# Expert 0's columns built on chip by one-hot products, in a fused attention and mixture-of-experts kernel

## The edit

Expert 0's transposed columns come no longer from a gather. Each token's rank for expert 0 becomes a one-hot row over the 288 slots (`first_slots`); ACT also writes the normalised rows as high parts (`normalise_high`), DVE their low parts (`rows_low`), and PE multiplies rows by one-hots (`columns`), high and low apart, 32 products in all. Expert 0's low weights are made in PSUM by identity times weights minus high weights (`low_parts`) and copied by ACT. The lists (`place`, `one_hots`, `token_ids`) and the gathers, expert 1's first, go beside expert 0's products. The load of expert 2's weights is issued earlier, `hid` has five buffers for three, and most of the idle products that only keep the clock up (`keep_clock_up`) are gone.

```diff
--- before
+++ after
 def _(sp):
             load_expert(0)
             load_expert(1)
+            sp.wait_ge(w_lo_ready, NP)
+            load_expert(2)
             for g in range(NG):
...
-            sp.wait_ge(gathered[0][2], 16)
-            for e in range(2, E):
+            for e in range(3, E):
                 sp.wait_ge(w_lo_ready, NP * (e - 1))
                 load_expert(e)
 def _(pe):
-            pe.wait_ge(searched, 1)
-            keep_clock_up(11, XNT[0])
+            def low_parts():
+                pe.wait_ge(raw_loaded[0], 16 * LOADS)
+                pe.wait_ge(minus_ready, 1)
+                pe.wait_ge(sim_copied, B)
+                pe.wait_ge(signs_counted, TPB * len(passes))
+                for n, (c0, c1) in enumerate(LOW_CHUNKS):       # 8 chunks of up to 512 columns
+                    if n >= 6:
+                        pe.wait_ge(low_read, n - 5)
+                    out = ps[:, LOW_BANKS[n], 0:c1 - c0]
+                    nc.tensor.matmul(out, ident[:], raw[0][:, c0:c1], start=True, stop=False)
+                    pe.wait_ge(w_hi_ready, 1 + max(i for i in range(NP) if PIECES[i][0] < c1))
+                    nc.tensor.matmul(out, minus_ident[:], w_hi[0][:, c0:c1], start=False, stop=True).then_inc(low_done, 1)
...
+            low_parts()
             pe.wait_ge(missed_ready, 1)
...
+            def columns(g):
+                for banks, rows, ready, done in ((COLS_HI, xn_hi, xn_hi_ready, columns_hi),
+                                                 (COLS_LO, xn_lo, xn_lo_ready, columns_lo)):
+                    for r in range(TPG):
+                        j = g * TPG + r
+                        pe.wait_ge(slots_ready, j + 1)
+                        pe.wait_ge(ready, j + 1)
+                        for k in range(KC):
+                            last = nc.tensor.matmul(ps[:, banks[k], 0:CAP], rows[:, j, k * P:(k + 1) * P],
+                                                    slot_hot[g][:, r, :], start=(j == 0), stop=(j == NT - 1))
...
+            columns(0)
+            ranks(1)
+            keep_clock_up(6, GB[0])
+            columns(1)
             pe.wait_ge(missed_seen, 1)
-            token_ids(0)
-            ranks(1)
-            token_ids(1)
...
-            keep_clock_up(10, GB[1])
-            pe.wait_ge(xnt_ready, B)
-            pe.wait_ge(lists_ready, 1)
-            x_transpose(0)
-            keep_clock_up(3, GB[1])
-            pe.wait_ge(extras_ready, 1)
-            for e in range(E):
+            gate_up(0, 0)
+            gate_up(0, 1)
+            gate_up(0, 2)
+            token_ids(0)
+            gate_up(0, 3)
+            gate_up(0, 4)
+            token_ids(1)
+            gate_up(0, 5)
+            pe.wait_ge(lists_ready, 2)
+            down_transposed(0, range(NB - 2))
+            pe.wait_ge(x_ready, 1)
+            x_transpose(1)
+            down_transposed(0, range(NB - 2, NB))
+            for e in range(1, E):
                 for i in range(NB):
                     gate_up(e, i)
 def _(act):
             for i in range(len(PIECES)):
                 nc.scalar.activation(piece(w_hi[0], i), piece(raw[0], i), ACT.Copy).then_inc(w_hi_ready, 1)
+            def low_part(n):
+                act.wait_ge(low_done, n + 1)
+                c0, c1 = LOW_CHUNKS[n]
+                nc.scalar.copy(w_lo[0][:, c0:c1], ps[:, LOW_BANKS[n], 0:c1 - c0]).then_inc(low_read, 1)
+            low_part(0)
+            low_part(1)
             act.wait_ge(ln1_ready, 2)
             for j in range(NT):
+                if j in (2, 4, 5, 6, 7):
+                    low_part({2: 2, 4: 3, 5: 4, 6: 5, 7: 6}[j])
                 nc.scalar.activation(xs[:, j, :], xs[:, j, :], ACT.Identity, ...)
+            low_part(7)
...
+            act.sem_inc(w_lo_ready, NP)
...
+            def normalise_high(b):      # as normalise, into xn_hi (fp32r)
...
             probabilities(0)
+            normalise_high(0)
             sum_turned(2)
+            normalise_high(1)
             sum_turned(3)
+            normalise_high(2)
             normalise(2)
+            normalise_high(3)
             normalise(3)
             probabilities(1)
 def _(dve):
+            def first_slots(g):
+                dve.wait_ge(rank_done, g + 1)
+                j = slice(g * TPG, (g + 1) * TPG)
+                ranks_of = ps[:, LOG[g], RANK_AT:RANK_AT + TPG * E].rearrange("p (r e) -> p r e", e=E)
+                step(nc.vector.scalar_tensor_tensor(slot_of[:, j], ranks_of[:, :, 0], 1.0, picked[:, j, 0],
+                                                    ALU.add, ALU.mult))
+                for r in range(TPG):
+                    nc.vector.tensor_scalar(slot_hot[g][:, r, :], iota_slot[:], slot_of[:, g * TPG + r:g * TPG + r + 1],
+                                            None, ALU.is_equal).then_inc(slots_ready, 1)
+            def rows_low(g):
+                j = slice(g * TPG, (g + 1) * TPG)
+                dve.wait_ge(xn_ready, (g + 1) * TPG)
+                dve.wait_ge(xn_hi_ready, (g + 1) * TPG)
+                nc.vector.tensor_tensor(xn_lo[:, j, :], xn[:, j, 0:H], xn_hi[:, j, :].bitcast(F32), ALU.subtract)\
+                  .then_inc(xn_lo_ready, TPG)
...
             residual(3)
+            first_slots(0)
+            rows_low(0)
+            pick(1)
+            first_slots(1)
+            rows_low(1)
+            x_lo(0)
             place(0)                    # now without its one-hot tables: they are one_hots(g)
-            pick(1)
+            hidden(0, 0)
+            one_hots(0)
+            hidden(0, 1)
             place(1)
+            hidden(0, 2)
+            h_low(0, 0)
+            one_hots(1)
+            hidden(0, 3)
...
+            h_low(0, 1)
+            hidden(0, 4)
+            h_low(0, 2)
+            hidden(0, 5)
+            for i in range(3, NB):
+                h_low(0, i)
             for i in range(len(GU_PIECES)):
-                w_low(0, i)
-            x_lo(0)
+                w_low(1, i)
+            x_lo(1)
...
-            for e in range(E):
+            for e in range(1, E):
                 hidden(e, 0)
 def _(pool):
-            for e in range(XG_SLOTS):
+            for e in (1, 0, 2):
                 gather(e)
```

More of the change, by code:

```diff
@@ L52 @@
 REST_AT = GU_COLS + (FB - 1) * H
+LOW_CHUNKS = [(c, min(c + 512, REST_AT)) for c in range(0, REST_AT, 512)]
+LOW_BANKS = [3, 0, 1, 2, 4, 5, 3, 0, 1]
 W_COLS = REST_AT + H
@@ L77 @@
 PROJ = [4, 5, 6, 7]
-XNT, LOG, IDS = [4, 5], [6, 0], 7
+XNT, LOG, IDS, MISSED = [4, 5], [6, 7], 4, 7
+COLS_HI, COLS_LO = [4, 5], [2, 3]
 RANK_AT = TPG * E
@@ L88 @@
 EXTRAS = 16
+HIDS = 5
 def block_rows(i):
@@ L151, in xattn_moe_kernel @@
         missed_any = sb("missed_any", [P, 1], I32)
-        work1 = sb("work1", [P, N], F32)
+        work1 = work[:, 0, :]
         top1 = sb("top1", [P, 8], F32)
@@ L179, in xattn_moe_kernel @@
         ones_f = sb("ones_f", [P, P], F32)
+        minus_ident = sb("minus_ident", [P, P], F32R)
         earlier = sb("earlier", [P, P], F16)
@@ L201, in xattn_moe_kernel @@
         minus_lo = sb("minus_lo", [P, 2 * TPG], F16)
-        first_of = sb("first_of", [P, 2, TPG], F32)
+        first_of = sb("first_of", [P, NG, 2, TPG], F32)
         hi_at = sb("hi_at", [P, 2 * TPG], F16)
@@ L222, in xattn_moe_kernel @@
         att_room, sim_room, xs_room = (t[:].rearrange("p j n -> p (j n)") for t in (att, sim, xs))
+        xn_hi, xn_lo = (w[1][:, 0:NT * H].rearrange("p (j h) -> p j h", h=H) for w in (w_hi, w_lo))
+        slot_hot = [w[1][:, NT * H:NT * H + TPG * CAP].rearrange("p (r s) -> p r s", s=CAP) for w in (w_hi, w_lo)]
+        slot_of = sb("slot_of", [P, NT], F32)
+        iota_slot = sb("iota_slot", [P, CAP], F16)
         silu = [att_room[:, i * CAP:(i + 1) * CAP] for i in range(2)]
-        hid = [att_room[:, (2 + i) * CAP:(3 + i) * CAP] for i in range(3)]
+        hid = [att_room[:, (2 + i) * CAP:(3 + i) * CAP] for i in range(HIDS)]
         h_hi = sb("h_hi", [P, NB * CAP + P - CAP_REST], F32R)
@@ L246, in xattn_moe_kernel @@
         padded = sem("padded")
+        xn_hi_ready, xn_lo_ready, slots_ready = sem("xn_hi_ready"), sem("xn_lo_ready"), sem("slots_ready")
+        columns_hi, columns_lo = sem("columns_hi"), sem("columns_lo")
         raw_loaded = [sem(f"raw_loaded{i}") for i in range(2)]
@@ L266, in xattn_moe_kernel @@
         sim_done, sim_copied, sig_ready = sem("sim_done"), sem("sim_copied"), sem("sig_ready")
[L267 removed]
+        sim_stats = sem("sim_stats")
         deviation_ready = sem("deviation_ready")
@@ L412, in _ @@
             last.then_inc(router_summed, 1)
-            pe.wait_ge(searched, 1)
-            keep_clock_up(11, XNT[0])
+            def low_parts():
[10 more added lines that the diff above has]
+                    nc.tensor.matmul(out, minus_ident[:], w_hi[0][:, c0:c1], start=False, stop=True).then_inc(low_done, 1)
+                pe.wait_ge(low_read, 3)
+                out, rest = ps[0:REST, LOW_BANKS[-1], 0:H], slice(REST_AT, W_COLS)
```

(98 more changed lines are left out.)

25 lines of the change are left out of this document (13 added, 12 removed).

## The program it belongs to

```python
# attention part, 4 batches of 256 tokens; h = ctx_512 (4,256,64), adj = layernorm(x)
sim = einsum('bhnd,bhmd->bnm', Q, K) / (sqrt(d) * H)
threshold = top_k(sim, 76)[0][:, :, -1:]
A = sigmoid(sim) * (sim >= threshold)
x = x + (1 - gamma) * adj + gamma * (A + A.T) / 2
# mixture of experts on xf = layernorm(x), 1024 tokens of 256; E = 8, F = 688, top 2
logits = xf @ router_w.T
top_v, top_i = top_k(logits, 2)
combine = sum(one_hot(top_i, E) * softmax(top_v)[..., None], axis=1)
y = einsum('etf,ehf->eth', silu(xf @ gate_w[e].T) * (xf @ up_w[e].T), down_w)
out = x + einsum('te,eth->th', combine, y)
```

## The kernel as it stood

| | |
|---|---|
| median of 3 runs | 197.63 us (196.89 to 198.41) |
| profiled execution's own time | 197.37 us |
| its span | 195.7 us |
| PE busy | 160.2 us (82%) |
| DVE busy | 146.8 us (75%) |
| ACT busy | 106.3 us (54%) |
| POOL busy | 85.6 us (44%) |
| chain that ended last | PE 65%, DVE 21%, POOL 3%, issue 3%, DMA 3% |
| mean granted clock of PE | 0.913 of full |

### Profiler output for the unedited kernel

One profiled execution on the slowest core, in us unless ns is written; L12 is line 12 of the kernel. 1 busy time (PEld: TensorE's weight loads), 2 busy tenths in 40 slices (PEclk: granted clock), 3 DMA queues, 4 the chain that ended last, 5 costly groups with the idle time before them and its releaser, 6 DMA issues.

```text
span 195.7 us, 3347 instructions
## 1 busy us (share of the span) xinstructions
PE 160.2 (82%) x1155; PEld 154.3 (79%) x1155; DVE 146.8 (75%) x420; ACT 106.3 (54%) x227; POOL 85.6 (44%) x96
## 2 busy tenths in 40 slices
PE   6940007999639699999999999999999999999930
PEld 5830007899639599999999999999999999999920
DVE  5599999887978299679769769769859859955410
ACT  2076999015530177477577577577587487444100
POOL 8150050025506760006826836836835835526260
PEclk9995555999856999999999999999999999999996
DMA  3899200003361359194397298298398221304040
GB/s 88 270 372 361 84 2 0 0 5 107 111 219 40 83 161 331 44 339 123 42 318 207 31 299 241 24 295 246 36 272 264 30 62 17 39 0 59 0 53 0
DMA packets 18498, 25.81 MB, mean 132 GB/s; under 512 B 6832, under 2 KB 12464, under 8 KB 18480
## 3 DMA queue, kind: packets, MB, share of 16 engines
q1 hardware_dynamic: 14464, 20.38, 30.5%
q0 software_dynamic: 3856, 5.06, 15.7%
q10 hardware_dynamic: 160, 0.15, 0.3%
HBM read 21.35 MB, written 4.49 MB: 132 GB/s over the span
## 4 chain that ended last, share of the span: by engine, by line
PE 65%; DVE 21%; POOL 3%; issue 3%; DMA 3%; ACT 0%; ACTq 0%; DVEq 0%; POOLq 0%
PE ps L552 17%; PE ps L511 12%; PE ps L517 12%; PE ps L512 12%; PE ps L501 3%; PE ps L562 2%; POOL out L1268 2%; DVE work L854 2%; DVE work L859 2%; DMA xg<-xn_rows,gather_ids 1%; PE ps L382 1%; DMA ctx_sb<-in_ctxT 1%; PE ps L423 1%; DVE stats_sim L794 1%; DVE stats L804 1%
## 5 line engine op out<-in xcount | busy, mean ns | idle before, releaser
L1268 POOL DMA_INDIRECT out<-y,scatter_ids x24 | 39.5, 1646 | 55.2 <-DVE y L1107 50.1
L511 PE MATMUL ps<-xt_hi,w_hi 128*128 128x288 f32 (+1 forms) x176 | 50.4, 301 | 0.1
L512 PE MATMUL ps<-xt_hi,w_lo 128*128 128x288 f32 (+1 forms) x176 | 49.4, 295 | 0.0
L295 DVE TENSOR_TENSOR w_lo<-raw,w_hi 128x688 fp32r<-128x688 f32 (+2 forms) x48 | 39.8, 848 | 0.2
L517 PE MATMUL ps<-xt_lo,w_hi 128*128 128x288 f32 (+1 forms) x176 | 38.0, 298 | 0.0
L1258 POOL DMA_INDIRECT xg<-xn_rows,gather_ids x24 | 28.6, 1191 | 12.8 <-issue 7.0
L511 PEld LDWEIGHTS ps<-xt_hi,w_hi 128*128 128x128 f32 (+1 forms) x176 | 32.6, 185 | 0.5 <-DVE att L1077 0.4
L512 PEld LDWEIGHTS ps<-xt_hi,w_lo 128*128 128x128 f32 (+1 forms) x176 | 32.8, 187 | 0.0
L719 ACT CAST w_hi<-raw 128x688 fp32r<-128x688 f32 (+1 forms) x42 | 32.5, 790 | 0.2
L378 PE MATMUL ps<-ones_f 128*128 128x128 f32 x84 | 15.7, 358 | 20.0 <-DVEq L1015 18.9
L378 PEld LDWEIGHTS ps<-ones_f 128*128 128x128 f32 x84 | 14.6, 268 | 20.1 <-DVEq L1015 19.0
(11 more groups left out here) (156 smaller groups left out, 257.1 us busy)
## 6 DMA issues: line engine op xcount, KB each, us to landing
raw<-in_down SPq DMA_DIRECT2D x8, 640.0 KB
raw<-in_gate SPq DMA_DIRECT2D x8, 624.0 KB
raw<-in_up SPq DMA_DIRECT2D x8, 624.0 KB
xn_rows<-xn SPq DMA_DIRECT2D x2, 528.0 KB, 3.4
xs<-in_x SPq DMA_DIRECT2D x1, 1024.0 KB, 6.8
raw<-in_down_rest SPq DMA_DIRECT2D x16, 48.0 KB
raw<-in_gate SPq DMA_DIRECT2D x8, 64.0 KB
raw<-in_up SPq DMA_DIRECT2D x8, 64.0 KB
```

The costliest lines, as they stand in the source:

```text
L295: return ns.tensor_tensor(w_lo[slot][:, c0:c1], raw[slot][:, c0:c1], w_hi[slot][:, c0:c1].bitcast(F32), ALU.subtract)
L511: nc.tensor.matmul(out, w_hi[s][:, c:c + width], xt_hi[:, k, :], start=(k == 0), stop=False)
L512: nc.tensor.matmul(out, w_lo[s][:, c:c + width], xt_hi[:, k, :], start=False, stop=False)
L1268: pool.indirect_dma_start(out=out_rows, in_=y[e % 2][t][:], in_offset=None, out_offset=bass.IndirectOffsetOnAxis(ap=scatter_ids[0:rows, c: ...
```

## Measured

Slower: a run takes 1.8% more time than it did.

The changed kernel takes 201.07 us (median of 4 runs, 200.41 to 201.61) against 197.31 us before (also 4 runs): a ratio of 1.0179, interval 1.0143 to 1.0216, so 1.8% or about 3.5 us slower. The profiled execution took 200.41 us with a span of 198.7 us. PE is busy for 167.7 us (before 160.2), ACT for 114.9 (106.3), POOL for 88.3 (85.6); DVE (146.4) hardly moved.

The account below looks back on a forecast made before the run. PE was taken as full from 82.31 us to nearly the end, so expert 1's start counts: list 71.5, rows 78.0, transpose 78.3, down products 1.7, start 80.0, 2.3 us earlier. Forecast 195.3 us, range 192.8 to 198.4.

Parts of the forecast that it names:

- forecast gain of 2.3 us: Expert 1's start: 80.0 us against 82.3, the stretch from there to nearly the end unchanged, giving 195.3 us.
- Expert 0 starts near 60 to 62 us: Start of expert 0's products: its first gate product near 60 to 62 us, against 67 before.
- The way to a slower end that I named: Expert 0's first blocks at 1.2 GHz: second ids slip 3 to 4 us, giving 199 us; slower by over 1%: 0.21.
- I count nothing: Front: low products on PE run before the threshold search ends, ACT's nine copies (about 5 us) in free time; no cost.
- The list of token numbers at 71.5 us: Beside expert 0's products: tables take turns with hidden blocks, second ids wait behind five gate and up blocks; list at 71.5.
- 6.5 us from list to landing of expert 1's rows: Expert 1's gather: 6.5 us as in the kernel before (59.54 to 66.04), so the rows land at 78.0.
- Two blocks of down products, 1.7 us, so expert 1 starts at 80.0: After the transpose ends at 78.3: 12 of 34 down products remain, 1.7 us; expert 1 starts at 80.0, against 82.3.

## Afterwards

### Why the prediction was wrong

I forecast 195.3 us (192.8 to 198.4) from a start of expert 1 that is 2.3 us earlier, with the rest unchanged. Measured were 201.07 us against 197.31 before, 1.8% slower.

**The main cause of the outcome.** The earlier start of expert 0 (its first product at 62.1 instead of 67.2 us) was spent in full on waiting for expert 1's rows, and two new losses make the 3.5 us. The larger is that wait's effect on the clock: PE waited from 77.1 to 80.8 us with one pair of transposes in between, its granted clock fell to 0.50, and it worked at 1.2 GHz until past 86 us. With 16 idle products put into the gap, nothing else changed, the kernel took 198.75 us, 1.22% or 2.4 us less. The smaller is in the front: expert 0's low weights, made by PE, stand ahead of the small product that the threshold check waits for. With that product moved forward three chunks as well, the time was 197.51 us, a ratio of 0.9991 to the kernel before: both losses together are the whole 1.8%. The forecast gain of 2.3 us was not there even so, as expert 1's rows still came late.

**Expert 0 starts near 60 to 62 us: right.** It was 62.13. The way to a slower end that I named, a half clock that lasts into expert 0's first blocks and delays the list, did not come: the clock was 1.00 from 50 to 62 us. That was in part luck. In the kernel that lets experts 0 and 1 wait for no gather, whose code is the same up to there, the profiled execution had 0.53 at 42 to 44 us and 0.50 at 56 to 58, and its list came at 74.44 us in place of 72.6. In the changed kernel the clock fell 18 us later, at a wait that I had counted as idle time only.

**"I count nothing" for the low products in the front: wrong.** They were to end before the threshold search. They ended at 38.3 us and the check of the thresholds was ready for its product at 35.7; DVE idled 2.0 us and symmetrising started 2.15 us later. I never sized them: an fp32 product of 512 columns is two instructions, 0.86 us at full clock and 1.71 at half, and the first of them ran at half. With the check's product moved ahead of the last three chunks, and nothing else changed, the kernel took 1.3 us less, not 2.1, as PE is still in them until 39.3. The nine copies on ACT did fall in its free time (the last ended at 38.8 us, symmetrising began at 40.75), but not by much: with the check's product moved, the last copy (39.29 to 39.66) is what symmetrising waits for.

**The list of token numbers at 71.5 us, against 72.6.** The order of blocks and tables was read rightly. The list was 1.1 us late where the front was 2.15 late, so about 1 us too much stood in my sum between the two.

**6.5 us from list to landing of expert 1's rows: wrong by 1.7 us.** It was 8.2. I took the time from the kernel before, in which DVE's four subtractions for the low weights ran beside the first two gather instructions and were nearly over at the third; here they run from 75.30 to 78.52 us, and the third gather's instruction took 3.15 us. With DVE held until that gather had landed, it took 0.89 us and the rows came 5.9 us behind the list. So the subtractions made it long. How they do so stays open: in the kernel before, a gather wholly beside the same four took 1.56 us, and in the kernel with DVE held, later gathers beside them took 1.59 and 1.19 us; all ended before DVE did. The Trainium skill, "SBUF — State Buffer", section "SBUF: two separate sides", tells of such a stall: while DVE runs an operation in a 2-port perf mode, such as a copy, GpSimd cannot write the descriptors of a DMA that it issues. The same page, section "Who interferes with whom", counts `tensor_tensor`, which these subtractions are, among the operations that did not stall a DMA. The measurement differs from that (3.15 us beside them, 0.89 without), and the measurement decides. In time this collision was worth about as much as the idle products (198.92 us): it shortens the gap so that the clock holds, while the low parts come later and take the rest back.

**"Two blocks of down products, 1.7 us, so expert 1 starts at 80.0": wrong, 84.4.** This is the step that failed by most: the wait for the rows was priced as idle time, and the half clock behind it at nothing. Of the 4.4 us, 1.1 are the list's, 1.7 the landing's, and 1.5 the 12 products at half clock, which took 3.18 us; the rest, 0.1, is in the transposes ahead of them. A further 1 us was lost in expert 1 until the clock rose, so that expert 2 started 3.1 us late. The Trainium skill, "TensorE: Matmul & The Clock Gate", section "HAM oscillation — how this bites in real kernels", says that a wait for a DMA can throttle PE so that the work behind it starts cold. The trace agrees: 0.95 at 78 to 80 us, 0.50 at 80 to 86.

**What stays open.** How much the late list costs in all was not isolated. With expert 1 reading rows that were on chip the kernel still took 201.97 us, as DVE then waited for expert 0's own gathered rows (91.2 us); with both waits gone it took 201.36 us, as expert 2's rows came at 93.3 us, and PE idled 2.8 us and lost its clock there. So three waits for gathered rows stand one behind the other. The two later ones are not the list's alone: from the start of the gather to the landing went 6.7 us for expert 0's last 32 rows and 6.6 us for 128 rows of expert 2, where expert 1's rows took 2.3 us for 32 with DVE held and 3.3 us for 128; beside the 6.6 us the DMA share was 1.02 to 1.04. A kernel in which none of the three waits was not tried. Why the front's clock falls in some executions and not in others of the same code stays open too.

### What to carry to other kernels

When a first stage is started earlier by moving the making of its successor's inputs beside it, follow the whole queue of those inputs, not the first: here nine gathers one after another, and slow transfers of the later ones, hid three waits, and taking away one or two of them gave nothing. Price a gap of PE twice, as idle time and as half clock behind it; a few idle products in a gap that cannot be closed are cheap. Work moved to an engine that looks free still stands in its queue: put what others wait for ahead of it.

### What the runs showed of the hardware

- Four DVE subtractions with both inputs in SBUF stretched one gather's instruction of 32 rows from 0.89 to 3.15 us. Three gathers that lay wholly beside such subtractions, one in the kernel before and two in the kernel with DVE held, took 1.56, 1.59 and 1.19 us. In the changed kernel's front a two-column product on POOL that takes 0.19 us took 1.24 beside a DVE subtraction of 1,024 columns, and ended with it.
- The granted clock held at 1.00 when PE's idle time around 80 us came in pieces of 0.87, 0.38 and 1.23 us (DVE held), and fell to 0.50 when it came as 0.93 and 2.61 us (the changed kernel). Behind one idle piece of 2.05 us in the front it held at 1.00 in the changed kernel, and fell to 0.53 in the profiled execution of a kernel whose front is the same.
- With the large low products in the front left out, ten executions fell in two groups, 196.81 to 197.65 us at a mean clock of 0.931 to 0.940 and 198.39 to 199.40 us at 0.918 to 0.926. In the profiled one, of the second group, PE idled 2.56 us, its clock was 0.50 from 42 to 44 us, and about 2 us of earlier start were gone by the time of the list.
- A gather of 128 rows took 3.3 us from its start to the landing at a mean DMA share of 0.29, and 6.6 us at 1.02 to 1.04.
